# A graph layer on one core: lone and joined node columns settled among 32 partitions, 164 joined tiles, in a spread order

### Which function is being tuned?

```python
# x: 50000 x 512 float32; src, dst: 75000 edges sorted by dst, one loop of each node among them
h = jnp.maximum(layernorm(x), 0.0)
x_l = h @ W_l.T + b_l
agg = segment_sum(x_l[src], dst)            # per node
deg = segment_sum(ones, dst)
return x + agg / jnp.maximum(deg, 1.0)[:, None] + h @ W_r.T
```

### Which lines change?

A pair of a partition and a column in the middle of the lists may hold a lone node in one partition and a joined one in another. The change takes 96 such columns (187 to 282), writes their keys to DRAM and reads them back turned by the row, so that a transpose of blocks of 32 by 32 deals them out among 32 partitions; each partition then sorts its 96 again, in twelve rounds. Of the 96, 56 columns become the last of the joined ones' first part, and the 40 before them are lone. Joined tiles go from 192 to 164. Their order is new: the columns of each number of slots are spread evenly over the joined stretch. The pace of the list steps is two in every fourth tile.

```diff
-CAPS = (192, 64, 16, 8, 4, 2, 1)
+CAPS = (164, 64, 16, 8, 4, 2, 1)
+ZONE, CERTAIN = 96, 108
+SQUARE = 32
...
-        light = list(range(self.alone, tiles - heavy))
-        dense = list(range(tiles - heavy, tiles))
-        mixed = []
-        for i, c in enumerate(dense):
-            share = len(light) // heavy
-            mixed += light[i * share:(i + 1) * share] + [c]
-        mixed += light[heavy * (len(light) // heavy):]
+        self.zone = tiles - CERTAIN - ZONE
+        heights = [sum(tiles - 1 - c < cap for cap in CAPS) for c in range(tiles)]
+        placed = []
+        for height in range(1, len(CAPS) + 1):
+            same = [c for c in range(self.alone, tiles) if heights[c] == height]
+            for i, c in enumerate(same):
+                first = 0.5 if len(same) > 1 else 0.35 + 0.3 * (height % 2)
+                placed.append(((i + first) / len(same), c))
+        self.column = list(range(self.alone)) + [c for _, c in sorted(placed)]
...
+            sp.wait_ge(zone_packed, 1)
+            for k in range(2):
+                sp.dma_start(zone_buffer[:, k, :], zone_keys[:, :]).then_inc(zone_stored, 16)
+            sp.wait_ge(zone_stored, 32)
+            for g in range(P // SQUARE):
+                turned_by_row = bass.AP(zone_buffer.tensor, g * SQUARE * 2 * ZONE + ZONE, [[2 * ZONE - 1, SQUARE], [1, ZONE]])
+                sp.dma_start(zone_skewed[g * SQUARE:(g + 1) * SQUARE, :].bitcast(i32), turned_by_row).then_inc(zone_back, 16)
...
-                    pool.wait_ge(ids_ready, u // 8 + 1)
+                    if u < ZONE_AT:
+                        pool.wait_ge(ids_ready, u // 8 + 1)
+                    elif u == ZONE_AT:
+                        pool.wait_ge(zone_ready, 1)
...
-                for r in range(8, ROUNDS):
+                until = -(-(ZONE_AT + ZONE) // 8)
+                for r in range(8, until):
                     yield from take_round(r, 0)
...
+                then(dve.scalar_tensor_tensor(high(zone_keys), zone_local[:, :], square_base[:, 2:3], zone_lone[:, :],
+                                              ALU.add, ALU.add))
...
+                for r in range(until, ROUNDS):
+                    yield from take_round(r, 0)
+
+
+                dve.wait_ge(zone_back, 16 * (P // SQUARE))
+                then(dve.transpose(zone_mixed[:, :], zone_skewed[:, :]))
+                yield
+                for r in range(ZONE // 8):
+                    c = slice(8 * r, 8 * r + 8)
+                    ready()
+                    then(dve.max(zone_top[:, c], zone_mixed[:, :]))
+                    yield
+                    ready()
+                    then(dve.match_replace(zone_mixed[:, :], zone_top[:, c], zone_mixed[:, :], 0.0))
+                    yield
...
+                dve.tensor_scalar(ids[:, ZONE_AT:ZONE_AT + ZONE], zone_local[:, :], square_base[:, 1:2], None, ALU.add)\
+                    .then_inc(zone_ready, 1)
...
+                then(dve.tensor_scalar(wide[:, 0:ZONE - MIXED], high(zone_top[:, 0:ZONE - MIXED]), float(APART), 0.0,
+                                       ALU.is_lt, ALU.add, accum_out=counts[:, 12:13]))
...
-                    for _ in range(2 if k % 6 == 0 else 1):
+                    for _ in range(2 if k % 4 == 0 else 1):
                         next(work, None)
```

More of the change, by code:

```diff
@@ L16 @@
 EARLY_ROUNDS, QUICK_ROUNDS = 2, 4
-CAPS = (192, 64, 16, 8, 4, 2, 1)
+CAPS = (164, 64, 16, 8, 4, 2, 1)
+ZONE, CERTAIN = 96, 108
+SQUARE = 32
+APART = 1 << 14
+OFFSET = 128
 CLASS = 512
@@ L42, in __init__ @@
         joined = CAPS[0]
-        heavy = CAPS[1]
         self.tiles, self.alone = tiles, tiles - joined
-        light = list(range(self.alone, tiles - heavy))
-        dense = list(range(tiles - heavy, tiles))
-        mixed = []
-        for i, c in enumerate(dense):
-            share = len(light) // heavy
-            mixed += light[i * share:(i + 1) * share] + [c]
-        mixed += light[heavy * (len(light) // heavy):]
-        self.column = list(range(self.alone)) + mixed
-        self.slots = [sum(tiles - 1 - c < cap for cap in CAPS) if c >= self.alone else 0 for c in self.column]
+        self.zone = tiles - CERTAIN - ZONE
[7 more added lines that the diff above has]
+        self.column = list(range(self.alone)) + [c for _, c in sorted(placed)]
+        self.slots = [heights[c] if c >= self.alone else 0 for c in self.column]
         self.row, self.hs = [], []
@@ L128, in one_pass @@
     plan = Plan(TILES)
-    ALONE, JOINED, HEAVY = plan.alone, CAPS[0], CAPS[1]
+    ALONE, JOINED, ZONE_AT = plan.alone, CAPS[0], plan.zone
+    MIXED = JOINED - CERTAIN
     PART = E // EP
@@ L136, in one_pass @@
     WL_STEPS = tuple(2 + 3 * f for f in range(FC))
-    CHECK_STEP = ALONE - 2
-    N_CHECKS = 12
+    N_CHECKS = 14
     with ExitStack() as ctx:
@@ L150, in one_pass @@
         unfold = sb("unfold", [P, 1], fp32)
+        zone_buffer = nc.dram_tensor("zone_buffer", [P, 2, ZONE], i32, kind="Internal").ap()
+        zone_keys = sb("zone_keys", [P, ZONE], i32)
+        zone_local = sb("zone_local", [P, ZONE], u16)
+        zone_lone = sb("zone_lone", [P, ZONE], u16)
+        zone_skewed = sb("zone_skewed", [P, ZONE], fp32)
+        zone_mixed = sb("zone_mixed", [P, ZONE], fp32)
+        zone_top = sb("zone_top", [P, ZONE], fp32)
+        row_no = sb("row_no", [P, 2], i32)
+        square_base = sb("square_base", [P, 3], fp32)
         zeros = sb("zeros", [P, D], fp16)
@@ L221, in one_pass @@
             sem("dve_chain"), sem("list_step"), sem("ids_ready"), sem("lists_done"))
+        zone_packed, zone_stored, zone_back, zone_ready = (
+            sem("zone_packed"), sem("zone_stored"), sem("zone_back"), sem("zone_ready"))
         checks_ready, checks_summed = sem("checks_ready"), sem("checks_summed")
@@ L241, in sync_program @@
             sp.wait_ge(ring_in, 16)
+            sp.wait_ge(zone_packed, 1)
[5 more added lines that the diff above has]
+                sp.dma_start(zone_skewed[g * SQUARE:(g + 1) * SQUARE, :].bitcast(i32), turned_by_row).then_inc(zone_back, 16)
+            sp.wait_ge(zone_back, 16 * (P // SQUARE))
         def pool_program(pool):
@@ L261, in pool_program @@
                           allow_small_or_imprecise_dtypes=True).then_inc(made, 1)
+            pool.iota(row_no[:, 0:1], pattern=[[0, 1]], base=0, channel_multiplier=1).then_inc(made, 1)
             pool.memset(win[:, 0, WINDOW:], N + CLASS).then_inc(made, 1)
@@ L422, in link @@
                 dve.wait_ge(dve_chain, step[0])
-            dve.wait_ge(made, 7)
+            dve.wait_ge(made, 8)
             dve.wait_ge(dst_in, 16)
@@ L511, in take_round @@
                     then(dve.match_replace(keys[:, since:], top[:, c], keys[:, since:], 0.0))
-                name_nodes(c).then_inc(ids_ready, 1)
+                if 8 * r < ZONE_AT:
+                    name_nodes(c).then_inc(ids_ready, 1)
                 yield
@@ L572, in list_nodes @@
                 yield
-                for r in range(8, ROUNDS):
+                until = -(-(ZONE_AT + ZONE) // 8)
+                for r in range(8, until):
                     yield from take_round(r, 0)
+                names = high(top[:, ZONE_AT:ZONE_AT + ZONE])
+                ready()
+                then(dve.tensor_scalar(row_no[:, 1:2], row_no[:, 0:1], 5, None, ALU.logical_shift_right))
+                then(dve.tensor_scalar(zone_local[:, :], names, CLASS - 1, None, ALU.bitwise_and))
@@ new lines, in list_nodes @@
+                then(dve.tensor_scalar(zone_lone[:, :], names, float(LONE), float(APART), ALU.is_ge, ALU.mult))
+                yield
+                ready()
+                then(dve.tensor_scalar(square_base[:, 0:1], row_no[:, 1:2], float(SQUARE * TILES), None, ALU.mult))
+                yield
+                ready()
+                then(dve.tensor_scalar(square_base[:, 1:2], square_base[:, 0:1], float(-OFFSET), None, ALU.add))
+                then(dve.tensor_scalar(square_base[:, 2:3], square_base[:, 0:1], -1.0, float(OFFSET), ALU.mult, ALU.add))
@@ new lines, in list_nodes @@
+                yield
+                ready()
+                then(dve.tensor_tensor(square_base[:, 2:3], square_base[:, 2:3], base[:, 0:1], ALU.add))
+                yield
+                ready()
+                then(dve.scalar_tensor_tensor(high(zone_keys), zone_local[:, :], square_base[:, 2:3], zone_lone[:, :],
+                                              ALU.add, ALU.add))
+                then(dve.tensor_copy(low(zone_keys), low(top[:, ZONE_AT:ZONE_AT + ZONE])))
+                yield
@@ new lines, in list_nodes @@
+                ready()
+                dve.tensor_copy(square_base[:, 0:1], square_base[:, 1:2]).then_inc(zone_packed, 1)
+                for r in range(until, ROUNDS):
+                    yield from take_round(r, 0)
+                dve.wait_ge(zone_back, 16 * (P // SQUARE))
+                then(dve.transpose(zone_mixed[:, :], zone_skewed[:, :]))
+                yield
```

(39 more changed lines are left out.)

### Where does the old version spend its time?

How to read it: one execution, slowest core, us unless ns; L and a number is a source line. 1 busy time by engine, 2 the same in 40 slices (tenths; PEclk the granted TensorE clock), 3 DMA queues, 4 the chain that set the end, 5 groups by cost and what they waited for, 6 DMA issues and landing times. The chain is left out here.

```text
span 1889.3 us, 28448 instructions
## 1 busy us (share of the span) xinstructions
PE 1786.8 (95%) x9368; PEld 947.8 (50%) x9369; DVE 1494.6 (79%) x3418; ACT 1071.8 (57%) x1661; POOL 1392.6 (74%) x1579
## 2 busy tenths in 40 slices
PE   1999999999999999999999999999999999998875
PEld 0455555555555445555555555555555555554432
DVE  5999999889766677777777777777777788888773
ACT  0666666666666555555555555555555555565552
POOL 2787777788877787777777777777777778888761
PEclk8999999999999999999999999999999999999997
DMA  3455555555555333333334444444444444444430
GB/s 110 150 166 177 167 176 176 174 173 174 178 179 173 130 111 107 102 103 104 116 116 125 123 134 142 136 146 140 143 150 140 150 135 141 140 137 135 123 99 34
DMA packets 87158, 261.32 MB, mean 138 GB/s; under 512 B 22374, under 2 KB 22374, under 8 KB 87011
## 3 DMA queue, kind: packets, MB, share of 16 engines
q0 software_dynamic: 85680, 256.79, 43.4%
q1 hardware_dynamic: 1332, 2.71, 0.4%
HBM read 181.11 MB, written 102.50 MB: 150 GB/s over the span
## 5 line engine op out<-in xcount | busy, mean ns | idle before, releaser
L804 PE MATMUL bank<-weights,turned 128*128 128x512 f16 x3128 | 745.0, 381 | 3.3 <-ACT turned L404 3.3
L318 POOL DMA_INDIRECT out_dram<-result,ids x391 | 404.0, 1033 | 145.3 <-issue 95.3
L291 POOL DMA_INDIRECT rows<-in_x_dram,ids x391 | 428.3, 1095 | 98.8 <-issue 77.0
L804 PEld LDWEIGHTS bank<-weights,turned 128*128 128x128 f16 x3128 | 291.7, 98 | 393.2 <-ACT turned L404 65.9
L404 ACT ACTIVATE turned<-bank 128x512 f16<-128x512 f32 x391 | 233.3, 597 | 315.5 <-PE bank L828 315.4
L699 DVE SCALAR_TENSOR_TENSOR result<-bank,fold,bias 128x512 f32<-128x512 f32 x391 | 289.7, 741 | 117.0 <-PE bank L842 116.9
L683 DVE TENSOR_TENSOR turned<-bank,turned 128x512 f16<-128x512 f32 x391 | 268.9, 688 | 137.8 <-ACT turned L404 135.9
L838 PE MATMUL bank<-weights,mix_turned 128*128 128x512 f16 x1536 | 362.9, 379 | 0.6 <-ACT mix_turned L394 0.6
L291 POOL DMA_INDIRECT rows<-in_x_dram,src_ids x287 | 292.1, 1018 | 87.8 <-issue 83.8
L374 ACT ACTIVATE h<-rows,norm 128x512 f32<-128x512 f32 x391 | 315.1, 806 | 73.2 <-DVE norm L748 62.3
L394 ACT ACTIVATE mix_turned<-bank 128x512 f16<-128x512 f32 x192 | 114.6, 597 | 372.3 <-PE bank L814 372.3
(11 more groups left out here) (156 smaller groups left out, 1180.4 us busy)
## 6 DMA issues: line engine op xcount, KB each, us to landing
rows<-in_x_dram,ids POOLq DMA_INDIRECT x391, 3.5
out_dram<-result,ids POOLq DMA_INDIRECT x391, 2.9
rows<-in_x_dram,src_ids POOLq DMA_INDIRECT x287, 3.5
raw_w<-in_L_gnn_W_r_dram SPq DMA_DIRECT2D x1, 1024.0 KB, 8.2
raw_w<-in_L_gnn_W_l_dram SPq DMA_DIRECT2D x1, 1024.0 KB, 10.4
dst_parts<-in_dst_dram SPq DMA_DIRECT2D x1, 293.0 KB
bias<-in_L_gnn_b_l_dram SPq DMA_DIRECT2D x1, 256.0 KB, 10.5
rows<-in_x_dram SPq DMA_DIRECT2D x1, 48.0 KB
```

What stands on the lines that cost most here:

```text
L291: pool.indirect_dma_start(out=rows[:, row % RING, :], out_offset=None, in_=x[:, :], in_offset=bass.IndirectOffsetOnAxis(ap=index, axis=0), ...
L318: pool.indirect_dma_start(out=out[:, :], out_offset=bass.IndirectOffsetOnAxis(ap=ids[:, c:c + 1], axis=0), in_=result[:, (k - 2) % RESULTS ...
L804: pe.matmul(out_banks[k % 4][:, :], turned[:, k % 2, 0, f, :], weights[:, 0, part, f, :], start=False, stop=False, skip_group_check=True)
```

### How long did it take before?

| What | Value |
|---|---|
| median of 3 runs | 1890.38 us |
| the profiled execution, own time | 1890.74 us |
| its span | 1889.3 us |
| PE (TensorE) busy | 1786.8 us, 95% |
| DVE (VectorE) busy | 1494.6 us, 79% |
| POOL (GpSimd) busy | 1392.6 us, 74% |
| ACT (ScalarE) busy | 1071.8 us, 57% |
| granted TensorE clock, mean | 0.984 |

### What did the forecast say?

The prediction took TensorE to bound the kernel where the change acts. Its sum was 1890.4 - 85 (28 tiles) - 15 (order) + 5 (pace) = 1795 us, 8 times in 10 between 1782 and 1809 us.

### What happened to the run time?

Faster: a run takes 5.8% less time than it did.

The kernel after takes 1781.06 us (median of 4, 1780.92 to 1782.02), before 1890.33 us (4 runs): a ratio of 0.9419, with a 95% interval of 0.9408 to 0.9431. That is 109 us less.

The account below looks back on a forecast made before the run.

Parts of the forecast that it names:

- What bounds the kernel: Lone and joined tiles: TensorE sets the time, 3.02 and 6.05 us a tile; turning 28 joined into lone saves 85 us.
- The order: Dense tiles at the end: of 30.6 us that TensorE waits there, spreading them returns half elsewhere and gains 15 us.
- The pace of list steps: VectorE beside some 75 tiles: 0.083 more list steps a tile, 0.07 us more in 3.02 us, priced at 5 us.
- The exchange through DRAM: Ahead of the tiles that need it: 13 rounds of other columns hide the round trip; it costs VectorE time only.
- The way to be slower: A node in the wrong kind of column starts a general pass over 391 tiles, ending above 3070 us; slower: chance 0.03.

### Why was the prediction wrong in size and right in direction?

The kernel went from 1890.33 to 1781.06 us, 109 us less, and the prediction was 1795 us. The main cause is the TensorE work of the 28 tiles that turned from joined into lone, 84.5 us. The new order of the dense tiles (those with three or more slots) brought the other 25 us, where 15 had been priced.

**What bounds the kernel: right.** TensorE sets the time: 3.02 us for a lone tile, 6.05 us for a joined one. Joined tiles turned into lone ones were to give 28 x 3.03 = 85 us. With the 28 tiles converted and the last 48 tiles left in their old order, the kernel took 1806.69 us against 1891.19 us for the kernel before on that chip: 84.5 us, the exchange and the faster pace included.

**The order: right in kind, too small, and this is the step that failed.** The prediction said that of the 30.6 us which TensorE waits at the end, half would return elsewhere, and set 15 us for it. It priced the idle time alone. The order of the dense tiles brought 25 us (1806.69 us with the old tail, 1781.06 us with the spread), and 28 us when it alone was changed in the kernel before (1891.19 to 1863.04 us).

The larger part of what the term lacked is the slow clock. The prediction read the falling clock (0.85 in one window) and set nothing for it. For the same 8920 instructions TensorE was busy 1705.0 us with the old tail and 1695.2 us with the spread: 9.8 of the 26.4 us between the two profiled spans are slower matrix work (some 1.5 us of it at the first joined tiles, the rest at the end). With the order alone changed in the kernel before, this part was 5.9 of 26.1 us. After a wait of 5.48 us in the kernel before, a group of four products took 1.89 us and not 1.03, near half speed, as at 1.2 GHz instead of 2.4. The Trainium skill (TensorE: Matmul & The Clock Gate, section "What's actually happening") says that the slow clock is the state of rest and activity releases it; the rows agree, since the next tile, with no wait ahead of it, ran at full speed.

The idle time itself was sized better: 16.6 us of it went in the first of these comparisons and 20.2 us in the second, against 15. That less than half of it returned elsewhere (13.7 us of waits where 33.1 us had been) is close to what was said, but in part by luck, as the reason given covers only some of it. The prediction took the stall for a matter of how many rows VectorE must handle in one tile. That is true of a dense tile that stands by itself: in the kernel after, the seven statistics of the densest tile go with a wait of TensorE of 1.06 us, and its six sums with one of 1.46 us. At the end of the kernel before, the larger part is a matter of distance. VectorE takes a tile's statistics three steps ahead of its sums. With dense tiles exactly three apart, both pile up in one step: seven statistics (4.24 us) and five sums (3.86 us) stood ahead of the low half of the mixed tile, which VectorE makes and TensorE needs, and TensorE idled 5.48 us. The same 16 tiles at the same density, but 2 and 4 apart in turn, took 1792.41 us, 14.3 us less than three apart. The spread order gives the dense tiles distances of 4 to 19, mostly about ten, and never three. The Trainium skill (Perfetto Trace Analysis, section "Tensor Engine Instruction (MATMUL, LD_WEIGHTS)") says that VectorE, ScalarE and GpSimd work through their queues strictly in order. By that rule work queued ahead delays what TensorE needs, and the rows agree: the low half began only as the last aggregates of that step ended (1843.1 us).

A further part of the waits comes from GpSimd, which the prediction did not name. It sends the gathers of a dense tile in one burst, ahead of the scale factors of the tile two in front. VectorE waited up to 6.92 us for those with dense tiles 2 and 4 apart, and 4.55 us beside the densest tile of the kernel after, where TensorE's longest wait, 4.64 us, follows. With dense tiles 4 apart VectorE's waits for GpSimd were at most 2.3 us and the kernel took 1786.19 us, but it has fewer dense tiles in a stretch too, so how much of the time these bursts cost is not shown.

**The pace of list steps: too dear.** VectorE sorts the lists in small steps beside the tiles, and taking five steps in four tiles instead of seven in six was priced at 5 us because VectorE was 99.36% busy. With the faster pace TensorE still had 529 to 531 instructions in every 100 us from 100 to 600 us, as before. Putting the old pace back gave 1779.30 us, 1.8 us less, nearly all of it ahead of the first tile; the kernel after starts its first tile at 50.7 to 51.6 us and with the old pace at 49.5 us. A price of 0 in the steady stretch and at most 2 us in all stands in place of 5. From 200 to 300 us VectorE was 95.27% busy with the old pace and 97.12% with the new. Both are under the 99.36% of the kernel before, because the change also drops nearly all of the 20 instructions that named nodes there (4.8 us). From 150 to 200 us, where the faster pace brings VectorE to 49.93 of 50 us, TensorE idled 0.02 us, so the busy share was no measure of what VectorE could still take.

**The exchange through DRAM: right.** The keys are written at 270.9 us, the reads go out at 274.2 us, and VectorE takes them at 334.3 us. TensorE has no gap there.

**The way to be slower: it did not come.** Had a node landed in a column of the wrong kind, a second pass over all tiles would have followed. It didn't run; the span ends 15 us after TensorE's last product.

With the 85 us of the tiles, the order as measured and the pace as measured: 1890.3 - 85 - (25 to 28) + 2 is 1779 to 1782 us, against 1781.06 us.

### What carries over to other kernels?

In a pipeline where an engine does one piece of work for tile k + a and another for tile k + b in the same step, heavy tiles at a distance of a - b load the same step twice; lay them at another distance, and check the same for every engine that issues in bursts. Here that distance was three tiles, and leaving it saved 14.3 us with nothing else changed. Price a stall of TensorE as the wait plus the slow work behind it, from the durations of the groups after a wait. Price work beside TensorE by whether TensorE's instruction rate moves, and not by the other engine's busy share.

### What did the runs show that was not expected?

- Waits of TensorE of 1.92 us in the kernel before were followed by full-speed groups (1.04 us for four), and those of 2.63 us and more by slow ones: the one of 2.63 us by 1.89 us for four and 2.50 for eight. But with the order alone changed a wait of 2.08 us was followed by slow groups (1.85 us for four and 2.81 for eight), and with dense tiles 4 apart one of 3.17 us by full-speed ones (1.04 and 1.89), so the length of the wait alone doesn't decide it. The slow clock can also come a group later: with the old tail, a wait of 2.63 us was followed by 1.04 us for four and 3.41 for eight.
- VectorE at 99.36% busy, by spans that overlap, cost TensorE nothing in those 100 us.
- What makes the last 4.7 us between dense tiles 4 apart at the end and the full spread is not settled. TensorE's waits from 800 us on differ by 2.4 us (16.1 and 13.7), and its busy time by 2.8 us (1698.0 and 1695.2).
